# A two-block graph network on eight cores: the fixed step orders of all five engines are replaced

## The edit

All five step lists are replaced; no function is edited. TensorE rotates through all eight PSUM banks from the start, where it used at most six for its first 90 steps. Low parts of the weights: number 0 moves from GpSimd to VectorE, 3, 8 and 9 from VectorE to GpSimd, 7 from GpSimd to VectorE. The pre-norms stay on their engines and take other places. Of the any-checks some change engine: ScalarE has 16 in place of 15, VectorE 32 in place of 33. The core of the diff:

```diff
 TENSOR_ORDER = (
-    (0, 0, "T", 0, 0), (1, 0, "T", 0, 1), (1, 0, "G", 0, 0), (0, 0, "G", 0, 1), (1, 0, "G", 0, 2), (2, 1, "T", 0, 0),
-    (3, 0, "H", 0, 0), (0, 1, "T", 0, 1), (4, 0, "H", 0, 1), (2, 0, "U", 0, 0), (3, 0, "U", 0, 1), (0, 1, "G", 0, 0),
-    (3, 1, "G", 0, 1), (0, 0, "X", 0, 0), (2, 0, "X", 0, 1), (3, 1, "G", 0, 2), (0, 1, "H", 0, 0), (2, 1, "H", 0, 1),
-    (4, 0, "T", 1, 0), (1, 0, "T", 1, 1), (3, 1, "U", 0, 0), (4, 1, "U", 0, 1), (1, 0, "G", 1, 0), (2, 0, "G", 1, 1),
+    (0, 0, "T", 0, 0), (1, 0, "T", 0, 1), (2, 0, "G", 0, 0), (3, 0, "G", 0, 1), (4, 0, "G", 0, 2), (5, 0, "H", 0, 0),
+    (6, 1, "T", 0, 0), (7, 1, "T", 0, 1), (0, 0, "H", 0, 1), (1, 0, "U", 0, 0), (2, 0, "U", 0, 1), (3, 1, "G", 0, 0),
+    (4, 1, "G", 0, 1), (6, 1, "G", 0, 2), (7, 0, "X", 0, 0), (5, 1, "H", 0, 0), (0, 0, "X", 0, 1), (1, 1, "H", 0, 1),
+    (2, 0, "T", 1, 0), (3, 1, "U", 0, 0), (4, 0, "T", 1, 1), (6, 1, "U", 0, 1), (7, 0, "G", 1, 0), (0, 0, "G", 1, 1),
...
-    (4, 2, "Y", 0), (0, 3, "P", 8), (5, 2, "Y", 1), (2, 3, "P", 9), (1, 3, "O", 1), (2, 3, "P", 10), (5, 3, "P", 11),
-    (0, 3, "O", 2, 0), (2, 3, "Y", 0, 0), (5, 3, "O", 2, 1), (2, 3, "Y", 0, 1), (0, 3, "Y", 1, 0), (0, 3, "Y", 1, 1),
+    (0, 3, "P", 8), (2, 3, "Y", 0, 0), (5, 3, "P", 9), (3, 3, "Y", 1, 0), (7, 3, "P", 10), (4, 3, "P", 11),
+    (1, 3, "O", 2, 0), (0, 3, "O", 2, 1), (2, 3, "Y", 0, 1), (3, 3, "Y", 1, 1),
 )
 SCALAR_ORDER = (
...
-    (0, "G", 0, 1), (0, "W", 4), (0, "G", 0, 2), (1, "T", 0, 0), (0, "W", 5), (1, "T", 0, 1), (0, "HH", 0, 0),
-    (0, "HH", 0, 1), (0, "E", 0, 0), (0, "E", 0, 1), (0, "EH", 0, 0), (1, "G", 0, 0), (0, "EH", 0, 1), (1, "G", 0, 1),
+    (0, "G", 0, 2), (1, "T", 0, 0), (0, "W", 4), (1, "T", 0, 1), (0, "W", 5), (0, "HH", 0, 0), (0, "E", 0, 0),
+    (1, "G", 0, 0), (0, "E", 0, 1), (0, "EH", 0, 0), (0, "EH", 0, 1), (0, "HH", 0, 1), (1, "G", 0, 1), (1, "G", 0, 2),
...
 VECTOR_ORDER = (
-    (0, "LNXa"), (0, "LNXb"), (0, "T", 0, 0), (0, "T", 0, 1), (0, "W", 1), (1, "LNXa"), (0, "W", 2), (0, "G", 0, 0),
+    (0, "LNXa"), (0, "LNXb"), (0, "W", 0), (0, "T", 0, 0), (0, "T", 0, 1), (0, "W", 1), (1, "LNXa"), (0, "G", 0, 0),
...
-    (2, "A", 9), (2, "O", 0), (2, "R", 8), (2, "S", 10), (2, "RS", 8), (3, "QK", 1), (3, "S", 0), (2, "A", 10),
-    (2, "S", 11), (2, "R", 9), (2, "R", 10), (2, "RS", 9), (2, "RS", 10), (3, "S", 1), (2, "R", 11), (2, "A", 11),
+    (3, "S", 0), (3, "S", 1), (1, "Y", 0), (3, "A", 1), (3, "R", 0), (2, "S", 8), (2, "S", 9), (3, "R", 1),
+    (3, "RS", 0), (3, "QK", 1), (3, "S", 2), (3, "S", 3), (3, "V", 0), (2, "A", 8), (1, "Y", 1), (2, "R", 8),
...
 GPSIMD_ORDER = (
-    (0, "LNXp"), (0, "W", 0), (0, "MASK"), (1, "LNXp"), (0, "W", 4), (0, "HL", 0, 0), (0, "HL", 0, 1), (0, "E", 0, 0),
-    (0, "E", 0, 1), (0, "EL", 0, 0), (0, "EL", 0, 1), (0, "X", 0, 0), (1, "MASK"), (0, "X", 0, 1), (0, "W", 6),
-    (0, "W", 7), (1, "HL", 0, 0), (1, "HL", 0, 1), (1, "E", 0, 0), (2, "LNXp"), (1, "EL", 0, 0), (2, "LNXb"),
+    (0, "LNXp"), (1, "LNXp"), (0, "MASK"), (0, "W", 3), (0, "W", 4), (0, "HL", 0, 0), (0, "E", 0, 0), (0, "E", 0, 1),
+    (0, "EL", 0, 0), (0, "HL", 0, 1), (0, "EL", 0, 1), (0, "X", 0, 0), (1, "MASK"), (0, "X", 0, 1), (2, "LNXp"),
+    (2, "LNXb"), (0, "W", 6), (1, "E", 0, 0), (1, "E", 0, 1), (1, "EL", 0, 0), (1, "HL", 0, 0), (1, "HL", 0, 1),
...
 SYNC_ORDER = (
-    (0, "ldx"), (0, "W", 0), (0, "W", 1), (0, "W", 2), (0, "ldan"), (1, "ldx"), (0, "W", 3), (0, "ldres"),
-    (1, "ldres"), (0, "ldat"), (0, "W", 4), (0, "W", 5), (0, "W", 8), (0, "VEC", 0), (0, "W", 6), (0, "ldac"),
-    (0, "VEC", 1), (0, "W", 7), (1, "ldat"), (0, "W", 9), (1, "ldan"), (2, "ldres"), (2, "ldx"), (2, "ldan"),
+    (0, "ldx"), (0, "W", 0), (0, "W", 1), (0, "W", 2), (1, "ldx"), (0, "W", 6), (1, "ldan"), (0, "W", 3), (0, "ldan"),
+    (0, "W", 4), (2, "ldx"), (0, "VEC", 0), (0, "ldat"), (0, "W", 5), (0, "VEC", 1), (0, "W", 8), (0, "W", 7),
+    (0, "ldres"), (0, "W", 9), (1, "ldat"), (3, "ldx"), (1, "ldres"), (2, "ldan"), (2, "ldat"), (0, "ldac"),
...
```

More of the change, by code:

```diff
@@ L83 @@
 TENSOR_ORDER = (
[37 rows of a table removed]
[37 rows of a table added]
 )
 SCALAR_ORDER = (
[33 rows of a table removed]
[33 rows of a table added]
 )
 VECTOR_ORDER = (
[47 rows of a table removed]
[46 rows of a table added]
 )
 GPSIMD_ORDER = (
[6 rows of a table removed]
-    (0, "CNORM"), (3, "LNXp"), (3, "LNXb"), (0, "ACC"), (2, "X", 0, 0), (2, "X", 0, 1), (1, "HL", 1, 0),
[11 rows of a table removed]
[18 rows of a table added]
     (3, "SC", 10), (3, "SC", 11),
@@ L227 @@
 SYNC_ORDER = (
-    (0, "ldx"), (0, "W", 0), (0, "W", 1), (0, "W", 2), (0, "ldan"), (1, "ldx"), (0, "W", 3), (0, "ldres"),
-    (1, "ldres"), (0, "ldat"), (0, "W", 4), (0, "W", 5), (0, "W", 8), (0, "VEC", 0), (0, "W", 6), (0, "ldac"),
-    (0, "VEC", 1), (0, "W", 7), (1, "ldat"), (0, "W", 9), (1, "ldan"), (2, "ldres"), (2, "ldx"), (2, "ldan"),
-    (3, "ldx"), (2, "ldat"), (0, "stack", 0), (3, "ldan"), (0, "stack", 1), (3, "ldat"), (0, "stack", 2),
-    (1, "stack", 0), (1, "ldac"), (1, "stack", 1), (3, "ldres"), (1, "stack", 2), (0, "store"), (2, "stack", 0),
-    (2, "ldac"), (2, "stack", 1), (2, "stack", 2), (3, "stack", 0), (3, "ldac"), (1, "store"), (3, "stack", 1),
-    (3, "stack", 2), (2, "store"), (3, "store", 0), (3, "store", 1),
+    (0, "ldx"), (0, "W", 0), (0, "W", 1), (0, "W", 2), (1, "ldx"), (0, "W", 6), (1, "ldan"), (0, "W", 3), (0, "ldan"),
+    (0, "W", 4), (2, "ldx"), (0, "VEC", 0), (0, "ldat"), (0, "W", 5), (0, "VEC", 1), (0, "W", 8), (0, "W", 7),
+    (0, "ldres"), (0, "W", 9), (1, "ldat"), (3, "ldx"), (1, "ldres"), (2, "ldan"), (2, "ldat"), (0, "ldac"),
+    (0, "stack", 0), (3, "ldan"), (0, "stack", 1), (3, "ldat"), (2, "ldres"), (0, "stack", 2), (3, "ldres"),
+    (1, "stack", 0), (1, "ldac"), (1, "stack", 1), (1, "stack", 2), (2, "stack", 0), (2, "ldac"), (3, "ldac"),
+    (2, "stack", 1), (0, "store"), (3, "stack", 0), (2, "stack", 2), (3, "stack", 1), (1, "store"), (3, "stack", 2),
+    (2, "store"), (3, "store", 0), (3, "store", 1),
 )
```

## What the kernel has to compute

```python
h = relu(layernorm(x))
# block 1: two layers
for l in range(2):
    u_left, u_right = h @ (h @ W_left[l].T).T / sqrt(H), h @ (h @ W_right[l].T).T / sqrt(H)
    u = u_left * triu(adj) + u_right * triu(adj, 1).T
    e = exp(u) * adj
    ctx = (e / (e.sum(2) + 1e-10)) @ (h @ W_lin[l].T + b_lin[l])
    h = relu(layer_norm(ctx, ln_a[l], ln_b[l]))
x = x + h
h = relu(layernorm(x))
# block 2: 12 heads of 32 features
q, k, v = heads(h @ Wq.T), heads(h @ Wk.T), heads(h @ Wv.T + bv)
scores = q @ k.T * scale + 2 * adj
p = nan_to_num(softmax(where(any(scores != 0), scores, -inf)))
x = x + (p @ v) @ Wo.T + bo
```

## Baseline

| what | value |
|---|---|
| median time | 261.32 us |
| profiled execution's own span, slowest core | 259.1 us |
| busy share: TensorE, VectorE, ScalarE, GpSimd | 90%, 81%, 60%, 51% |
| TensorE waits over 2 us | 7.2 (first transposes), 4.5, 2.9 and 2.3 us |
| graph 1's mask load, issue to landing | 18.0 us |
| bias vector load, issue to landing | 16.9 us |
| head stacks in the chain that ended last | 2% of the span |

### Its profile

One profiled execution on the slowest core, in us unless ns is written; L12 is line 12 of the kernel. 1 busy time (PEld: TensorE's weight loads), 2 busy tenths in 40 slices (PEclk: granted clock), 3 DMA queues, 4 the chain that ended last, 5 costly groups with the idle time before them and its releaser, 6 DMA issues.

```text
span 259.1 us, 5300 instructions; the slowest of 8 cores (254.0 to 259.1 us)
## 1 busy us (share of the span) xinstructions
PE 234.3 (90%) x1744; PEld 220.3 (85%) x1744; DVE 210.0 (81%) x640; ACT 154.8 (60%) x454; POOL 132.6 (51%) x173
## 2 busy tenths in 40 slices
PE   0498697599999999999999999999999999995995
PEld 0388596599999999999999989988998888983784
DVE  2664857993879889977999898998899999999752
ACT  1634263313422414225636698897998999999770
POOL 2443446535932697309616235855256955466440
PEclk9999999599999999999999999999999999999799
DMA  6999991000310000006500134270246429314011
GB/s 165 306 307 275 313 324 72 4 0 1 123 41 1 3 0 1 3 6 217 173 32 1 46 119 139 67 222 4 88 138 204 164 96 317 134 46 164 0 63 62
DMA packets 19307, 28.78 MB, mean 111 GB/s; under 512 B 1360, under 2 KB 15696, under 8 KB 19152
## 3 DMA queue, kind: packets, MB, share of 16 engines
q1 hardware_dynamic: 19280, 28.45, 34.4%
HBM read 14.29 MB, written 1.57 MB: 61 GB/s over the span
## 4 chain that ended last, share of the span: by engine, by line
PE 71%; SPq 9%; DMA 9%; DVE 7%; issue 2%; POOL 1%; ACT 1%; DVEq 0%
PE ps_bank L1000 48%; DMA layers_b_mask<-in_adj_b 7%; PE ps_bank L1130 6%; PE ps_bank L1083 6%; SPq L468 5%; PE ps_bank L1119 4%; PE ps_bank L1151 2%; DMA heads_b_qk_stack<-heads_b_qk_parts 2%; PE ps_bank L1041 2%; PE ps_bank L1160 1%; SPq L489 1%; DVE layers_a_rstd L827 1%; DVE heads_a_neg_t L946 1%; DVE layers_a_z L833 1%; PE ps_bank L1090 1%
## 5 line engine op out<-in xcount | busy, mean ns | idle before, releaser
L653 POOL TENSOR_TENSOR heads_a_prob<-heads_a_prob,heads_a_row_sum 128x512 f32<-128x512 f32 x31 | 32.4, 1049 | 34.5 <-DVE heads_a_row_sum L968 34.2
L741 ACT ACTIVATE heads_a_prob<-heads_a_neg_t,heads_a_neg_max 128x256 f32<-128x256 f32 x72 | 35.9, 511 | 2.4 <-PE ps_bank L1130 2.2
L946 DVE CUSTOM_DVE_ANT_0 heads_a_neg_t<-ps_bank,heads_a_adj_c 128x256 f32<-128x256 f32 x72 | 27.2, 415 | 0.8 <-PE ps_bank L1119 0.7
L699 ACT ACTIVATE layers_a_g_hi<-ps_bank 128x512 fp32r<-128x512 f32 x18 | 10.7, 594 | 26.3 <-PE ps_bank L1000 26.3
L638 POOL TENSOR_TENSOR layers_a_h_lin_lo<-layers_a_z,layers_a_h_lin_hi 128x384 fp32r<-128x384 f32 x12 | 11.7, 981 | 19.9 <-ACT layers_a_h_lin_hi L713 19.9
L1130 PE MATMUL ps_bank<-always_ident,heads_a_prob 128*128 128x128 f32 x144 | 20.4, 274 | 0.2 <-POOL heads_a_prob L653 0.2
L773 ACT ACTIVATE heads_a_prob_t<-ps_bank 128x512 f32<-128x512 f32 x36 | 19.9, 595 | 0.0
L869 DVE TENSOR_TENSOR layers_a_g_lo<-ps_bank,layers_a_g_hi 128x512 fp32r<-128x512 f32 x18 | 12.4, 687 | 9.0 <-ACT layers_a_g_hi L699 8.9
L1000 PE MATMUL ps_bank<-layers_a_hT_hi,layers_a_hi_left 128*128 128x256 f32 x54 | 16.1, 298 | 3.5 <-POOL layers_a_lo_left L658 2.9
L1130 PEld LDWEIGHTS ps_bank<-always_ident,heads_a_prob 128*128 128x128 f32 x144 | 16.6, 140 | 1.6 <-issue 0.8
L653 POOL TENSOR_TENSOR heads_b_prob<-heads_b_prob,heads_b_row_sum 128x512 f32<-128x512 f32 x12 | 12.5, 1040 | 8.3 <-DVE heads_b_row_sum L968 8.0
(11 more groups left out here) (260 smaller groups left out, 909.9 us busy)
## 6 DMA issues: line engine op xcount, KB each, us to landing
heads_a_qk_stack<-heads_a_qk_parts SPq DMA_DIRECT2D x36, 256.0 KB, 2.6
heads_b_qk_stack<-heads_b_qk_parts SPq DMA_DIRECT2D x12, 256.0 KB, 3.0
layers_a_x_in<-in_x SPq DMA_DIRECT2D x3, 384.0 KB, 3.8
layers_a_raw_left<-in_w SPq DMA_DIRECT2D x2, 576.0 KB, 9.3
layers_a_raw_right<-in_w SPq DMA_DIRECT2D x2, 576.0 KB, 11.2
layers_a_raw_lin<-in_w SPq DMA_DIRECT2D x2, 576.0 KB, 12.1
layers_a_mask<-in_adj_b SPq DMA_DIRECT2D x3, 384.0 KB, 3.2
always_residual<-in_x SPq DMA_DIRECT2D x3, 384.0 KB, 14.0
```

What stands on the lines that cost most here:

```text
L653: pool.tensor_tensor(pair, pair, scale, ALU.mult).then_inc(prob_ready["pool"].sem(g), 1)
L741: ins = act.activation(heads[g].prob[:, k % PROB_BUFS, i, :], heads[g].neg_t[:, k % 2, i, :], ACT.Exp, bias=heads[g].neg_max[:, col:col + ...
L946: ins = dve.tensor_tensor_reduce(heads[g].neg_t[:, k % 2, i, :], banks[BANK[g, *step]][:, i * NODES:(i + 1) * NODES], heads[g].adj_c[:, qb ...
```

## Expected

TensorE was taken to set the time. From 261.3 us: less 3.5 (wait), 1.5 (slow clock), 0.5 (bias vector) and 1.5 (end), plus 1 (new orders), gives 255.3 us, range 250.0 to 261.0.

## Timing with the edit

The kernel now needs 3.1% less time.

The kernel takes 253.5 us (median of four runs; 252.41 us the fastest), against 261.24 us before, 7.7 us less. The ratio is 0.9687, 95% interval 0.9653 to 0.9721, so 3.1% faster. The ratio leaves out one run of 277.51 us, whose cores of one die showed a granted clock of only 0.82 to 0.90; the other three have a median of 253.2 us. The profiled execution's span on its slowest core is 251.7 us, where it was 259.1 us.

The account below looks back on a forecast made before the run.

Parts of the forecast that it names:

- GpSimd's queue as the cause of the 4.5 us wait: TensorE's wait at 48.15 us: GpSimd stood 2.29 us before graph 1's mask, computing the standard deviation only behind it.
- the 15 us forecast: Graph 1's mask, issued behind 3,072 KB instead of 9,984 KB, was to land near 15 us at roughly 300 GB/s.
- The weight split beside VectorE: Before TensorE's 48.15 us wait: beside GpSimd's split, VectorE needed 2.58 us for a 128x1 operation and 2.44 us for scaling.
- 3.5 us of wait and 1.5 us of slow clock: Around 48 us on TensorE: the change should remove about 3.5 us of the wait and 1.5 us of slow-clock work.
- the terms before 60 us: The predicted early savings: 3.5 us of wait, 1.5 us of slow clock and 0.5 us for the bias vector.
- The bias vector worth under 1 us, since weight 5 is now late: It comes 832 KB earlier; under 1 us, as ScalarE splits later-queued weight 5 before the linear projection's high part.
- The end, 1.5 us from the early partial projections less 1 us for the new orders: Output projections' first two thirds before the last probability transposes save 1.5 us; GpSimd's order and interleaved score steps cost 1.
- the gaps before 240 us: From 220 to 240 us TensorE has 3.15 us of gaps, while VectorE and ScalarE are busy over 19 of 20 us.
- The strongest way to end slower, queues of VectorE and ScalarE waiting for each other in the interleaved part: Interleaved score steps, 220 to 240 us: queue waits of 8 us or more, about 264 us; chance of slower 0.11.

## Review

### Why the prediction was right

It forecast 255.3 us with a range of 250.0 to 261.0, and 253.5 us was measured. The main cause of the outcome is one TensorE wait of 4.5 us near 48 us, with the half-clock stretch behind it. The old order of GpSimd's steps made it, and the new orders remove it. Swapping two GpSimd steps in the old kernel, and nothing else, gave 254.32 us (ratio 0.9745), which is 81% of the whole change's gain (2.55 of 3.13%); by its interval it could be anything from 63% to all of it. Averaged over the eight cores, where the time goes by the slowest, the swap's part is smaller: a mean span of 257.3 us before, 251.0 with the swap and 247.9 after. The wait itself is shown to be the cause. Which part of the new lists removes it there is shown less well, as more than one part would.

- **GpSimd's queue as the cause of the 4.5 us wait: right.** A mask whose load landed at 40.8 us stood in front of a 0.56 us step whose result TensorE needed. With the mask behind that step the wait fell to 1.1 us. In the new kernel the mask's load is issued earlier and landed at 17.1 us, near the 15 us forecast, and TensorE has graph 1's products to do between the two row blocks. Putting a weight split back ahead of the small step there changed the time by no more than the noise (254.14 us), though seven of the eight cores then waited 0.8 to 1.2 us.
- **The weight split beside VectorE: right, and separately shown.** VectorE's 128x1 operation with two operands in SBUF took 2.58 us beside a 2.63 us split on GpSimd, and ended with it. With the splits moved away and the mask left blocking it took 0.16 us, and the scaling 0.62 us in place of 2.44. That alone cut TensorE's wait to 1.1 us too (258.07 us, ratio 0.9878), so the long wait needed both delays. The Trainium skill, page "SBUF — State Buffer", section "SBUF: two separate sides", says that a VectorE operation with two SBUF inputs and a GpSimd operation that reads SBUF share an exclusive lock, which the one that starts first holds for its whole length. The traces agree: VectorE's operation ended with the split, at 45.03 and 45.02 us; the reciprocal, with one input, kept its 0.16 us beside a split, and an operation reading PSUM its 0.68 us.
- **3.5 us of wait and 1.5 us of slow clock: right in kind, small in size.** TensorE was 7.3 us ahead by 30 us of its work, where the terms before 60 us came to 5.5 us. All its waits up to there fell from 18.4 to 12.3 us. With the two GpSimd steps swapped alone it was 7.0 us ahead: 4.6 us of waits fewer and the half clock gone. The half clock after the 4.5 us wait had cost about 2.4 us, an estimate: granted 0.50 from 47 to 50 us, of which 1.85 busy, so 0.9 us, and 0.70 over the next 5 us, so 1.5 us. A shorter half-clock stretch remains after the new 2.3 us wait (granted 0.58 from 35 to 39 us).
- **The bias vector worth under 1 us, since weight 5 is now late: the traces fit it, no run measured it alone.** VectorE added the bias at 27.02 us in place of 29.15, but ScalarE stood for weight 5 until 30.52 us, and TensorE's context product waited 2.3 us behind it. The kernel before had a 2.3 us wait behind its own late bias vector, which is gone.
- **The end, 1.5 us from the early partial projections less 1 us for the new orders: net right, made of larger pieces, and in part by luck.** Putting these projections back in the new kernel cost 2.0 us (255.15 us). But TensorE's lead had fallen from 8.1 to 5.1 us between 180 and 200 us of work before it recovered to 8.0 us. The fall lies where steps of graphs 2 and 3 interleave: TensorE waits there 0.32 us for scaled probabilities and 0.79 and 1.17 us for the DMAs that stack q and k, where the kernel before has one wait of 0.15 us. The recovery is mostly gaps that the kernel before has from 234 to 245 us: waits of 0.77, 1.44 and 1.08 us and a granted clock of 0.66 over the last 5 us, against waits of 0.87 and 0.47 us and a full clock in the new one. The forecast named the gaps before 240 us, but not the half clock behind them nor waits for stacks. This much the two traces show; no run took it apart.
- **The strongest way to end slower, queues of VectorE and ScalarE waiting for each other in the interleaved part: it did not decide here.** It is real, though: with the early projections and the steps O 0 and O 1 moved forward in the old lists, not far enough on ScalarE and VectorE, the kernel took 261.53 us and the swap's gain of 7 us was gone.

Bank rotation, one of the change's most visible parts, brought nothing alone. On the first 34 steps of the old order it removed a 2.3 us wait, and the long wait grew from 4.5 to 5.7 us. That kernel took 263.42 us, 0.85% slower, but it also had a new 1.7 us wait where the rotated steps met unchanged ones on one bank. What stays open is whether the rotation is needed for the new order, whether the earlier load of graph 1's mask would have been enough in the old one, and how the last 0.6% between the swap alone (0.9745) and the whole change (0.9687) divides; their intervals overlap.

### What to carry to other kernels

Look through each in-order queue for a step that waits on a late load and has a short, urgent step behind it. The remedy can be a swap of two steps, worth most of what a new schedule gave here. Long GpSimd operations that read SBUF belong where VectorE has no urgent operation with two SBUF inputs. Order lists are tuned as a whole: partial projections placed early were worth 2 us in one schedule, and carried into another, together with two steps they need, they lost about 7 us. So move a step only together with the steps that feed it, on every engine.

### What the runs showed of the hardware

I had not expected the length of a TensorE wait to foretell the clock so poorly. After the 1.1 us waits near 43 us the granted clock stayed full. After every wait of 2.9 us or more behind the first 15 us of a trace, 16 of them over all runs and cores, it was half. Between these, waits of the same length go either way. With the banks rotated each of the eight cores waited 1.70 to 1.73 us at the same step near 72 us, behind the same work; from 72 to 78 us the granted clock was 0.72 on two of them and 1.00 on six. In the kernel before, a wait of 2.31 us at 29.77 us left one core at full clock and a wait of 2.33 us at the same step halved another's. Which of two such waits costs more could not be read from its length, nor from the step that it stood at.
